# Squares taken from the PSUM bank and two normalisations moved from ScalarE to VectorE, in a two-layer decoder on eight cores

## The chip, the cores and the metric

One Trainium2 chip; the program runs on all 8 of its cores, each with its own four batches (two pairs). The metric is the time of the slowest core in device microseconds, as the median of several executions. Engines are named as in the profile: PE (TensorE), DVE (VectorE), ACT (ScalarE), POOL (GpSimd), SP (SyncE, which here only issues DMAs).

## The reference, cut to what matters

```python
x = x + _L0_xattn_ref(_layernorm(x), ctx, ctx, Wq, Wk, Wv, Wo, bo, g)   # linear attention, dim 64
x = x + _L0_ffn_ref(_layernorm(x), A, B, Wr, br)                         # routed low-rank FFN: the "y" step
x = x + _L1_xattn_ref(_layernorm(x), ctx, Wq, Wk, Wv, Wo, qn_w, kn_w)    # 32 heads, 8 key groups: "z" feeds it
x = x + _L1_ffn_ref(_layernorm(x), w_q, scales)

# end of _L0_xattn_ref
out = jnp.einsum('bcn,oc->bon', out, Wo) + bo[None, :, None]
norm = jnp.maximum(jnp.sqrt(jnp.sum(out * out, axis=1, keepdims=True)), 1e-12)
return out / norm * g * np.sqrt(DIM)

def _layernorm(x, axis=-1, eps=1e-05):
    m = jnp.mean(x, axis=axis, keepdims=True)
    v = jnp.var(x, axis=axis, keepdims=True)
    return (x - m) / jnp.sqrt(v + eps)
```

x is 32 x 64 x 512; a core holds it as two pairs of 128 rows x 512.

## The kernel before, in words

Each engine runs a list of named steps written out by hand in the tables PE_ORDER, ACT_ORDER, POOL_ORDER and DVE_ORDER; a step name with numbers (context_project:2.0) is a function of that name called with these arguments. An engine takes its steps strictly in that order, and each step waits on semaphores for what it reads or overwrites. So a step that waits holds everything behind it on its engine.

Four parts share the engines. The first layer's linear attention for pairs 0 and 1 (project, exponentials, transposes, context, mix, output). The context of the second layer, groups 0 to 7: context_project on PE, context_evacuate and context_keys on ACT, context_values and context_scale on DVE, context_root on POOL, with the weights split into a high part on ACT (weights) and a low part on POOL (weights, L1032). Then, for each pair, the chain between the layers, and from about 86 us on the second layer's 16 attention steps, which fill the rest of the program.

The chain between the layers, for pair p, in the order of its data: output (PE, L475, bank op) → store_output (ACT, L797, obuf = bank + bias) → square (ACT, L803, sq = obuf squared) → sum_squares (PE, L487) → bound_sum (DVE) → inverse_norm (POOL, L1005) → widen (ACT, L810) → widen_norm (PE, L495) → first_residual (DVE, L1176 to L1182: scale, add to x, statistics in ymom) → y_root (POOL, L220 to L223: add, power, two products, for scale and bias) → normalise_y (ACT, L817) → transpose_y (PE, L503) → copy_y → router_and_low → router_logits → router_exp → scale_low → transpose_low → copy_low → ffn_output (PE, L524) → second_residual (DVE, L1204 to L1208) → z_root (POOL) → normalise_z (ACT, L843) → transpose_z (PE, L530) → z_high, z_low. Pair 0 goes through it from 50 to 83 us, pair 1 from 80 to 114 us.

What waits for a part of this chain and isn't in it: context_project:2.0 on PE writes bank op again, and waits for o_stored, which store_output:0 gives. context_keys:3 and 5 on PE wait for context_scale of the same group on DVE. On POOL, behind y_root:1 stands weights:7, and behind z_root:1 stand context_root:6 and 7, query_root:0, key_root:0 and kq_low:1.0 to 1.3; query_root:0 (L1045, q_r) is what scale_queries:0 (DVE, L1276, qs) and then transpose_queries:0 (PE, L620) wait for, and kq_low:1.3 is what queries:1 waits for. SP issues the loads of the second layer's output weights, and behind them the key and query weights of group 1, when both pairs' ymom are there.

Of the kernel before, what the change touches and what calls it, by code (L numbers as in the profile page):

```python
# [97 lines left out]
    exp_q:1.3 copy_q:1.1.1 normalise_y:0 copy_k:1.3.0 copy_k:1.3.1 copy_y:0 weights:5 kq_high:0.3 context_keys:3  # L98
    copy_g:1 router_exp:0 copy_q:1.2.0 copy_q:1.2.1 copy_low:0 copy_q:1.3.0 copy_q:1.3.1 context_evacuate:4
    weights:6 normalise_z:0 store_output:1 square:1 z_high:0 context_keys:4 widen:1 context_evacuate:5 weights:7  # L100
    normalise_y:1 evacuate:0 copy_y:1 router_exp:1 square_queries:0 copy_low:1 context_keys:5 context_evacuate:6
    context_evacuate:7 kq_high:1.0 kq_high:1.1 wo_high:0.0 kq_high:1.2 kq_high:1.3 normalise_z:1 copy_queries:0
    copy_keys:0 wo_high:0.1 wo_high:0.2 context_keys:6 context_keys:7 exp_scores:0 z_high:1 evacuate:1 wo_high:0.3
# [12 lines left out]
    kq_high:6.2 attended_high:7 square_queries:11 probs_high:8 evacuate:12 copy_queries:10 kq_high:6.3 copy_keys:10
    wo_high:5.0 wo_high:5.1 copy_queries:11 attended_high:8 kq_high:7.0 kq_high:7.1 square_queries:12 exp_scores:10
    evacuate:13 copy_keys:11 probs_high:9 kq_high:7.2 copy_keys:12 probs_high:10 attended_high:9 kq_high:7.3
    wo_high:5.2 square_queries:13 copy_queries:12 wo_high:5.3 exp_scores:11 attended_high:10 evacuate:14
    copy_keys:13 wo_high:6.0 copy_queries:13 wo_high:6.1 exp_scores:12 evacuate:15 square_queries:14 probs_high:11  # L120
    wo_high:6.2 wo_high:6.3 exp_scores:13 attended_high:11 square_queries:15 copy_queries:14 copy_keys:14
    probs_high:12 f1_high:0 wo_high:7.0 attended_high:12 wo_high:7.1 wo_high:7.2 probs_high:13 copy_keys:15
    copy_queries:15 exp_scores:14 attended_high:13 wo_high:7.3 probs_high:14 f1_high:1 exp_scores:15
    attended_high:14 probs_high:15 f1_high:2 attended_high:15 u_high:0 f1_high:3 u_high:1
# [24 lines left out]
    context_scale:2 sum_q:1.2 max_q:1.3 subtract_q:1.3 first_residual:0 context_values:3 context_scale:3  # L149
    reciprocal_q:1.2 sum_q:1.3 reciprocal_q:1.3 router_logits:0 scale_low:0 scale_mix:1 second_residual:0  # L150
    context_values:4 context_scale:4 bound_sum:1 z_low:0 first_residual:1 context_values:5 context_scale:5
    router_logits:1 scale_low:1 second_residual:1 sum_queries:0 context_values:6 context_values:7 scale_queries:0
    values_low:0 context_scale:6 context_scale:7 scale_keys:0 max_scores:0 reciprocal_probs:0 values_low:1 z_low:1
    scale_keys:1 wo_low:0.0 wo_low:0.1 sum_queries:1 probs_low:0 scale_queries:1 values_low:2 scale_keys:2
    wo_low:0.2 wo_low:0.3 wo_low:1.0 sum_queries:2 scale_queries:2 attended_low:0 values_low:3 max_scores:1
    sum_queries:3 scale_queries:3 reciprocal_probs:1 scale_keys:3 max_scores:2 values_low:4 wo_low:1.1 wo_low:1.2
# [76 lines left out]
def decoder(nc, S, const, memory, dram, out):  # L233
# [12 lines left out]
    zn = yn  # L246
# [1337 lines left out]
```

## Time and profile before

| | us |
|---|---|
| median of 3 runs (all: 278.21, 278.85, 293.36) | 278.85 |
| the profiled execution's own time | 277.42 |
| its span on the slowest core, 7 (all cores 273.8 to 275.1) | 275.1 |
| PE busy, share of the span | 258.0, 94% |
| ACT busy | 187.8, 68% |
| DVE busy | 171.1, 62% |
| POOL busy | 159.5, 58% |

The span runs from the first to the last instruction of a core; 2.3 us of the execution's time lie around it. The mean granted TensorE clock of the eight cores is 0.981 to 0.994 of full speed. PE's records are pipelined, so a busy PE is not PE at its peak. Times in the trace count from the start of the span.

### The profile page before, as it was taken

The page shows a single profiled execution, that of the slowest core. Times are in us where ns is not written, and L with a number is a line of the kernel's source. Part 1 is how long each engine was busy: PE and PEld are TensorE (multiplying, and loading weights), DVE is VectorE, ACT ScalarE, POOL GpSimd, SP SyncE. Part 2 cuts the span into 40 slices and gives each one's busy share as a digit, 9 for nine tenths or more (in the row PEclk, how much of TensorE's full clock was granted, in tenths as well). Part 3 has the DMA queues.
Part 4 walks back from the last instruction along what each step waited for, and adds up shares of the span by engine and source line. Part 5 has one row for each costly group of instructions (what it writes and reads, how often), then busy time and mean ns, then how long its engine had stood idle before and what let it go on. Part 6 is the DMA issues. An engine that isn't in the chain of part 4 may idle for free.

```text
span 275.1 us, 5113 instructions; the slowest of 8 cores (273.8 to 275.1 us)
## 1 busy us (share of the span) xinstructions
PE 258.0 (94%) x1716; PEld 213.1 (77%) x1716; DVE 171.1 (62%) x327; ACT 187.8 (68%) x503; POOL 159.5 (58%) x186
## 2 busy tenths in 40 slices
PE   5799999999999758879999999999999999999895
PEld 5467674689859547769888898898988889888773
DVE  0599898687345254654484577755775485878663
ACT  2378889797975567738793887967676777687320
POOL 1106376586967459529879758689564961331650
PEclk9999999999999995979999999999999999999999
DMA  4999700000000850640473328533174103722002
GB/s 105 287 286 318 268 2 1 2 0 2 2 1 1 223 160 13 216 147 7 131 246 123 114 79 235 183 115 121 43 227 163 68 5 106 272 76 76 1 2 77
DMA packets 9530, 31.03 MB, mean 113 GB/s; under 512 B 1568, under 2 KB 1824, under 8 KB 9504
## 3 DMA queue, kind: packets, MB, share of 16 engines
q1 hardware_dynamic: 9216, 30.17, 35.2%
q10 hardware_dynamic: 288, 0.52, 0.7%
q8 instruction: 14, 0.23, 0.3%
q14 instruction: 12, 0.10, 0.1%
HBM read 30.17 MB, written 0.52 MB: 112 GB/s over the span
## 4 chain that ended last, share of the span: by engine, by line
PE 84%; DVE 4%; DMA 3%; POOL 3%; issue 2%; ACT 2%; SPq 0%; POOLq 0%; DVEq 0%
PE op L1376 6%; PE op L1378 6%; PE op L1377 6%; PE kp L634 5%; PE tqp L1376 5%; PE tqp L1378 5%; PE tqp L1377 5%; PE kp L620 3%; PE kp L406 3%; PE gmp L441 3%; DMA qT<-in_l_wo 3%; PE op L475 3%; PE op L564 3%; PE qp L395 2%; PE qp L1376 2%; PE gmp L1376 2%
## 5 line engine op out<-in xcount | busy, mean ns | idle before, releaser
L1038 POOL TENSOR_TENSOR l_wkq<-raw_kq,l_wkq 128x768 fp32r<-128x768 f32 x32 | 59.0, 1863 | 10.0 <-ACT l_wkq L885 10.0
L1376 PE MATMUL op<-l_wkq,latent_t 128*128 128x512 f32 x64 | 26.6, 415 | 2.5 <-DVE qs L1276 2.1
L885 ACT ACTIVATE l_wkq<-raw_kq 128x768 fp32r<-128x768 f32 x32 | 25.7, 849 | 2.5 <-DMA raw_kq<-in_l_w 2.5
L1063 POOL TENSOR_TENSOR p_norm<-p_exp,prec 128x512 f32<-128x512 f32 x16 | 16.6, 1040 | 18.1 <-DVE prec L1291 14.6
L1376 PE MATMUL tqp<-l_wo,oT 128*128 128x512 f32 x64 | 26.2, 410 | 0.1
L1378 PE MATMUL op<-l_wkq,latent_t 128*128 128x512 f32 x64 | 25.7, 401 | 0.0
L1377 PE MATMUL op<-l_wkq,latent_t 128*128 128x512 f32 x64 | 25.6, 400 | 0.0
L1378 PE MATMUL tqp<-l_wo,oT 128*128 128x512 f32 x64 | 25.2, 393 | 0.0
L1377 PE MATMUL tqp<-l_wo,oT 128*128 128x512 f32 x64 | 25.0, 391 | 0.0
L940 ACT ACTIVATE p_exp<-kp,bias 128x128 f32<-128x128 f32 x64 | 22.7, 376 | 2.6 <-DVE bias L1284 2.6
L998 POOL TENSOR_TENSOR qn<-qn,qrec 128x1024 f32<-128x1024 f32 x8 | 15.1, 1902 | 10.0 <-DVE qrec L1144 9.9
L1376 PE MATMUL gmp<-l_wkq,latent_t 128*128 128x256 f32 x64 | 19.2, 300 | 0.0
L1377 PE MATMUL gmp<-l_wkq,latent_t 128*128 128x256 f32 x64 | 18.0, 281 | 0.0
L1378 PE MATMUL gmp<-l_wkq,latent_t 128*128 128x256 f32 x64 | 17.9, 280 | 0.0
L1045 POOL TENSOR_TENSOR q_r<-q_ms,consts 128x4 f32<-128x4 f32 x16 | 16.8, 1049 | 1.3
L1269 DVE TENSOR_REDUCE q_ss<-q_sq 128x4 f32<-128x512 f32 x16 | 10.9, 681 | 10.5 <-ACT q_sq L913 10.5
L1276 DVE TENSOR_TENSOR qs<-op,q_r 128x512 f32<-128x512 f32 x16 | 11.0, 689 | 9.8 <-POOL q_r L1045 9.7
L1284 DVE TENSOR_REDUCE bias<-kp 128x4 f32<-128x512 f32 x16 | 11.0, 685 | 9.0 <-PE kp L634 8.9
L913 ACT ACTIVATE q_sq<-op 128x512 f32<-128x512 f32 x16 | 9.6, 598 | 9.7 <-PE op L1378 9.6
L1376 PEld LDWEIGHTS op<-l_wkq,latent_t 128*128 128x128 f32 x64 | 12.2, 190 | 5.1 <-issue 2.9
L1296 DVE TENSOR_TENSOR pT<-qp,pT 128x512 fp32r<-128x512 f32 x16 | 11.0, 687 | 6.1 <-ACT pT L948 6.0
L1378 PEld LDWEIGHTS op<-l_wkq,latent_t 128*128 128x128 f32 x64 | 12.3, 192 | 2.9
(257 smaller groups left out, 794.9 us busy)
## 6 DMA issues: line engine op xcount, KB each, us to landing
raw_kq<-in_l_w SPq DMA_DIRECT2D x16, 768.0 KB, 5.6
raw_kv<-in_l_w SPq DMA_DIRECT2D x8, 512.0 KB, 13.6
obuf<-in_l_w SPq DMA_DIRECT2D x8, 512.0 KB, 4.3
raw_wo<-in_l_w SPq DMA_DIRECT2D x8, 512.0 KB, 4.2
raw_kq<-in_f_wq SPq DMA_DIRECT2D x3, 256.0 KB, 5.7
raw_kq<-in_f_sc SPq DMA_DIRECT2D x3, 256.0 KB, 6.1
cn<-in_ctx SPq DMA_DIRECT2D x2, 256.0 KB, 6.6
xres<-in_x SPq DMA_DIRECT2D x2, 256.0 KB, 7.1
```

The source lines that it names most:

```text
L634: mm = nc.tensor.matmul(sp_[:, at:at + P], qT[:, b, half * P:(half + 1) * P], keys(i, b), start=True, stop=True)
L885: nc.scalar.activation(kq(group, 0, q * KQ_PIECE, KQ_PIECE), raw_piece(raw_kq, q, KQ_PIECE), ACT.Copy).then_inc(S["kq_high"], 1)
L940: last = nc.scalar.activation(pe_[:, a, :], sp_[:, a * P:(a + 1) * P], ACT.Exp, bias=bias[:, a:a + 1], accum_out=psum_[:, a:a + 1])
L998: nc.gpsimd.tensor_tensor(heads(qn[:, :, j, :]), heads(qn[:, :, j, :]), spread(qrec[:, p, :, j, :], L0_DH), ALU.mult).then_inc(S["q_norm"], 1)
L1038: nc.gpsimd.tensor_tensor(kq(group, 1, q * KQ_PIECE, KQ_PIECE), raw_piece(raw_kq, q, KQ_PIECE), plain(kq(group, 0, q * KQ_PIECE, KQ_PIECE) ...
L1045: return nc.gpsimd.tensor_tensor(root[:], mean[:], consts[:, 0:n], ALU.pow)
L1063: nc.gpsimd.tensor_tensor(pn[:], pe_[:], spread(prec[:], P), ALU.mult).then_inc(S["p_normed"], 1)
L1276: nc.vector.tensor_tensor(qs[:].rearrange("p (h d) -> p h d", h=GROUP), qp.rearrange("p (h d) -> p h d", h=GROUP), spread(q_r[:], P), ALU. ...
L1284: nc.vector.tensor_reduce(bias[:], sp_.rearrange("p (a k) -> p a k", a=4), AX.X, ALU.max, negate=True).then_inc(S["bias_ready"], 1)
L1376: nc.tensor.matmul(out, stationary[0], moving[0], start=first, stop=False)
L1377: nc.tensor.matmul(out, stationary[0], moving[1], start=False, stop=False)
L1378: return nc.tensor.matmul(out, stationary[1], moving[0], start=False, stop=last)
```

## The change

For the first-layer output the order of two ACT steps is turned round. square now reads bank op and adds the bias itself, without waiting for obuf; store_output follows it and also waits for it. For pair 0 the step weights:3 stands between the two, as before. first_residual, which reads obuf, now waits for o_stored.

normalise_y and normalise_z leave ACT for DVE. There they stand directly behind first_residual and second_residual, as one tensor_scalar each, (x - mean) * r, where the mean is read from ymom or zmom; the bias column is no longer needed, so y_root and z_root on POOL have two instructions in place of four (inverse_deviation). The rewriting of ymom and zmom now waits for the normalised tile. PE's and POOL's tables, and all other rows of ACT's and DVE's, are as before.

```diff
-    copy_q:0.3.0 copy_q:0.3.1 exp_q:1.0 exp_q:1.1 exp_k:1.2.0 exp_k:1.2.1 store_output:0 weights:3 square:0
+    copy_q:0.3.0 copy_q:0.3.1 exp_q:1.0 exp_q:1.1 exp_k:1.2.0 exp_k:1.2.1 square:0 weights:3 store_output:0
...
+def inverse_deviation(nc, chain, mom, r, consts):
+
+    chain.link(nc.gpsimd.tensor_tensor(r[:, 0:1], mom[:, 1:2], consts[:, LN_COL:LN_COL + 1], ALU.add))
+    return nc.gpsimd.tensor_tensor(r[:, 1:2], r[:, 0:1], consts[:, 0:1], ALU.pow)
...
             def store_output(p):
 
+                act.wait_ge(S["sq_done"], p + 1)
+                nc.scalar.activation(pair_of(obuf, p), op0, ACT.Identity, bias=bo[:]).then_inc(S["o_stored"], 1)
+
+            def square(p):
+
                 if p == 0:
                     act.wait_ge(S["f_in"], 80)
                 act.wait_ge(S["o_done"], p + 1)
-                nc.scalar.activation(pair_of(obuf, p), op0, ACT.Identity, bias=bo[:]).then_inc(S["o_stored"], 1)
-
-            def square(p):
-
-                act.wait_ge(S["o_stored"], p + 1)
                 at_least(act, S["ss_done"], p)
-                nc.scalar.activation(sq[:], pair_of(obuf, p), ACT.Square).then_inc(S["sq_done"], 1)
+                nc.scalar.activation(sq[:], op0, ACT.Square, bias=bo[:]).then_inc(S["sq_done"], 1)
...
-                nc.scalar.activation(yn[:], pair_of(xres, p), ACT.Identity, bias=yr[:, 2:3],
-                                     scale=yr[:, 1:2]).then_inc(S["yn_ready"], 1)
...
                 at_least(pool, S["yn_ready"], p)
-                inverse_root(nc, chain, ymom, yr, consts).then_inc(S["yr_ready"], 1)
+                inverse_deviation(nc, chain, ymom, yr, consts).then_inc(S["yr_ready"], 1)
...
+                dve.wait_ge(S["o_stored"], p + 1)
                 dve.wait_ge(S["rp_done"], p + 1)
...
-                at_least(dve, S["yr_ready"], p)
+                at_least(dve, S["yn_ready"], p)
...
+            def normalise_y(p):
+
+                dve.wait_ge(S["yr_ready"], p + 1)
+                at_least(dve, S["zt_done"], p)
+                nc.vector.tensor_scalar(yn[:], pair_of(xres, p), ymom[:, 0:1], yr[:, 1:2], ALU.subtract,
+                                        ALU.mult).then_inc(S["yn_ready"], 1)
```

How instructions stand on the engines, at three places. ACT at pair 0's output, before:

```order
L797 ACTIVATE obuf<-op,l_bo 128x512
L790 ACTIVATE kv_high<-raw_kv 128x1024
L803 ACTIVATE sq<-obuf 128x512
L768 ACTIVATE kexp,ksum<-kp,knmax 128x512 x2
L746 ACTIVATE kT<-tkp 128x512
L746 ACTIVATE kT<-tqp 128x512
L870 ACTIVATE context_ks,context_ss<-op 128x128 x2
```

and now:

```order
L809 ACTIVATE sq<-op,l_bo 128x512
L796 ACTIVATE kv_high<-raw_kv 128x1024
L801 ACTIVATE obuf<-op,l_bo 128x512
L774 ACTIVATE kexp,ksum<-kp,knmax 128x512 x2
L752 ACTIVATE kT<-tkp 128x512
L752 ACTIVATE kT<-tqp 128x512
L862 ACTIVATE context_ks,context_ss<-op 128x128 x2
```

The store to obuf, which frees bank op, and the square have changed places around the weight copy kv_high. DVE behind pair 0's first residual (ymom is its last result), before:

```order
L1179 BN_STATS ystats<-xres 128x6
L1181 MEMSET spare 128x1
L1182 BN_AGGR ymom<-ystats 128x2
L1228 TENSOR_TENSOR v_first<-op,v_first 64x2x128 x2
L1238 TENSOR_TENSOR context_ks<-op,context_r 128x256
L1144 RECIPROCAL qrec<-qsum 128x2x8
L1138 TENSOR_REDUCE qsum<-qn 128x2x8
```

and now:

```order
L1172 BN_STATS ystats<-xres 128x6
L1174 MEMSET spare 128x1
L1175 BN_AGGR ymom<-ystats 128x2
L1181 TENSOR_SCALAR normalised<-xres,ymom,yr 128x512
L1235 TENSOR_TENSOR v_first<-op,v_first 64x2x128 x2
L1245 TENSOR_TENSOR context_ks<-op,context_r 128x256
L1136 RECIPROCAL qrec<-qsum 128x2x8
L1130 TENSOR_REDUCE qsum<-qn 128x2x8
```

The normalisation stands ahead of group 3's context values (v_first), of its context_scale (context_ks) and of reciprocal_q:1.2 (qrec). POOL from pair 1's y_root to query_root:0, before:

```order
L220 TENSOR_TENSOR yr<-ymom,consts 128x1
L221 TENSOR_TENSOR yr<-yr,consts 128x1
L222 TENSOR_TENSOR yr<-ymom,yr 128x1
L223 TENSOR_TENSOR yr<-yr,consts 128x1
L1032 TENSOR_TENSOR kv_low<-raw_kv,kv_high 128x1024
L220 TENSOR_TENSOR zr<-zmom,consts 128x1
L221 TENSOR_TENSOR zr<-zr,consts 128x1
L222 TENSOR_TENSOR zr<-zmom,zr 128x1
L223 TENSOR_TENSOR zr<-zr,consts 128x1
L1023 TENSOR_TENSOR context_ms<-context_ss,consts 128x2
L1026 TENSOR_TENSOR context_r<-context_ms,consts 128x2
L1023 TENSOR_TENSOR context_ms<-context_ss,consts 128x2
```

and now:

```order
L221 TENSOR_TENSOR yr<-ymom,consts 128x1
L222 TENSOR_TENSOR yr<-yr,consts 128x1
L1024 TENSOR_TENSOR kv_low<-raw_kv,kv_high 128x1024
L221 TENSOR_TENSOR zr<-zmom,consts 128x1
L222 TENSOR_TENSOR zr<-zr,consts 128x1
L1015 TENSOR_TENSOR context_ms<-context_ss,consts 128x2
L1018 TENSOR_TENSOR context_r<-context_ms,consts 128x2
L1015 TENSOR_TENSOR context_ms<-context_ss,consts 128x2
```

The two products of each root (the writes of yr and zr that follow the power) are gone, so the weight split kv_low follows directly behind the power that the normalisation on DVE waits for.

## Rows read from the trace of the kernel before

**Rows 1.** Windows of core 7, busy us (instructions) by engine, then clock, DMA share, GB/s.

```profile
core 7: us, PE busy (x) PEld busy (x) DVE busy (x) ACT busy (x) POOL busy (x), PEclk, DMA share, GB/s
50.00:90.00 40.00, 40.00 (x359) 33.58 (x356) 22.30 (x49) 30.61 (x68) 30.28 (x31) 1.00 0.01 2
103.00:109.00 6.00, 4.75 (x20) 4.00 (x21) 2.19 (x6) 5.07 (x10) 5.92 (x6) 0.50 0.01 1
```

**Rows 2.** The page's chain that ended last, by engine.

```profile
PE 84%; DVE 4%; DMA 3%; POOL 3%; issue 2%; ACT 2%; SPq 0%; POOLq 0%; DVEq 0%
```

**Rows 3.** Timeline of ACT, pair 0's output: start us, us, instruction, [idle before <- releaser].

```profile
50.59 0.69 ACT L797 ACTIVATE obuf<-op,l_bo 128x512 f32<-128x512 f32 x1 [1.52 <-PE op L475]
51.67 1.06 ACT L790 ACTIVATE kv_high<-raw_kv 128x1024 fp32r<-128x1024 f32 x1 [0.40 <-PE kp L406]
52.64 0.62 ACT L803 ACTIVATE sq<-obuf 128x512 f32<-128x512 f32 x1
```

**Rows 4.** Timeline of PE, first product of context_project:2.0.

```profile
52.32 0.36 PE L1376 MATMUL op<-kv_high,kv_low 128*128 128x256 f32 x1
```

**Rows 5.** Timelines of POOL, DVE and PE around pair 0's y_root and z_root.

```profile
66.96 0.56 POOL L221 TENSOR_TENSOR yr<-yr,consts 128x1 f32<-128x1 f32 x1
66.51 0.86 DVE L1228 TENSOR_TENSOR v_first<-op,v_first 64x256 fp32r<-64x256 f32 x2 [1.23 <-ACT v_first L874]
67.46 0.42 DVE L1238 TENSOR_TENSOR context_ks<-op,context_r 128x256 f32<-128x256 f32 x1
69.01 0.38 PE L537 MATMUL op<-ident,context_ks 128*128 128x128 f32 x2
78.14 0.19 POOL L220 TENSOR_TENSOR zr<-zmom,consts 128x1 f32<-128x1 f32 x1 [2.17 <-DVE zmom L1208]
```

**Rows 6.** The new instruction's form, in the first layer's normalise: ns min/median/max.

```profile
L1100 DVE TENSOR_SCALAR xn<-xres,moments,rstd x2: 536/536/537, 10.8 to 33.2; 128x512 f32<-128x512 f32 x2
```

**Rows 7.** Timelines of POOL, ACT and PE at pair 1's y_root.

```profile
89.24 0.56 POOL L221 TENSOR_TENSOR yr<-yr,consts 128x1 f32<-128x1 f32 x1
90.14 0.19 POOL L223 TENSOR_TENSOR yr<-yr,consts 128x1 f32<-128x1 f32 x1
90.28 2.35 POOL L1032 TENSOR_TENSOR kv_low<-raw_kv,kv_high 128x1024 fp32r<-128x1024 f32 x1
90.37 0.81 ACT L817 ACTIVATE normalised<-xres,yr 128x512 f32<-128x512 f32 x1 [2.66 <-POOL yr L223]
91.24 0.66 PE L503 MATMUL tqp<-ident,normalised 128*128 128x128 f32 x4 [0.59 <-ACT normalised L817]
```

**Rows 8.** Timelines of POOL, DVE and PE at pair 1's z_root.

```profile
99.09 0.56 POOL L221 TENSOR_TENSOR zr<-zr,consts 128x1 f32<-128x1 f32 x1
100.13 0.19 POOL L1023 TENSOR_TENSOR context_ms<-context_ss,consts 128x2 f32<-128x2 f32 x1
102.30 1.01 POOL L1045 TENSOR_TENSOR q_r<-q_ms,consts 128x4 f32<-128x4 f32 x1
103.34 0.69 DVE L1276 TENSOR_TENSOR qs<-op,q_r 128x512 f32<-128x512 f32 x1 [1.10 <-POOL q_r L1045]
104.17 1.09 PE L620 MATMUL kp<-ident,qs 128*128 128x128 f32 x4 [4.28 <-DVE qs L1276]
```

**Rows 9.** POOL and DVE side by side, twice; and q_r's 16 durations (ns min/median/max).

```profile
L1045 POOL TENSOR_TENSOR q_r<-q_ms,consts x16: 1007/1016/1563, 102.3 to 242.7; 128x4 f32<-128x4 f32 x16
175.59 1.56 POOL L1045 TENSOR_TENSOR q_r<-q_ms,consts 128x4 f32<-128x4 f32 x1
175.59 0.68 DVE L1244 TENSOR_TENSOR l_wo<-raw_wo,l_wo 128x512 fp32r<-128x512 f32 x1
162.88 1.04 POOL L1063 TENSOR_TENSOR p_norm<-p_exp,prec 128x512 f32<-128x512 f32 x1 [1.06 <-DVE prec L1291]
163.70 0.77 DVE L1244 TENSOR_TENSOR l_wo<-raw_wo,l_wo 128x512 fp32r<-128x512 f32 x1
```

**Rows 10.** The chain at the same instruction: on core 0, then on core 7.

```profile
121.57 0.44 PE kp L620 x4
```

```profile
122.71 0.85 PE kp L620 x4
```

More of the change, by code:

```diff
@@ L99 @@
[L99 to L103, printed above, removed]
@@ L124 @@
-    attended_high:14 probs_high:15 f1_high:2 attended_high:15 u_high:0 f1_high:3 u_high:1
+    exp_q:1.3 copy_q:1.1.1 copy_k:1.3.0 copy_k:1.3.1 copy_y:0 weights:5 kq_high:0.3 context_keys:3 copy_g:1
+    router_exp:0 copy_q:1.2.0 copy_q:1.2.1 copy_low:0 copy_q:1.3.0 copy_q:1.3.1 context_evacuate:4 weights:6
+    square:1 store_output:1 z_high:0 context_keys:4 widen:1 context_evacuate:5 weights:7 evacuate:0 copy_y:1
+    router_exp:1 square_queries:0 copy_low:1 context_keys:5 context_evacuate:6 context_evacuate:7 kq_high:1.0
@@ L148 @@
     reciprocal_q:1.0 reciprocal_q:1.1 max_k:1.3 bound_sum:0 subtract_q:1.2 context_values:2 reciprocal_k:1
[L149 to L156, printed above, removed]
-    scale_keys:4 reciprocal_probs:2 sum_queries:4 probs_low:1 wo_low:1.3 scale_queries:4 max_scores:3 add_output:0
@@ L173 @@
-    attended_low:11 values_low:15 wo_low:6.3 sum_queries:15 probs_low:12 scale_keys:15 add_output:11
-    scale_queries:15 attended_low:12 max_scores:14 probs_low:13 wo_low:7.0 wo_low:7.1 reciprocal_probs:14
-    add_output:12 attended_low:13 f1_weight:1 max_scores:15 probs_low:14 wo_low:7.2 f1_weight:2 wo_low:7.3
-    reciprocal_probs:15 add_output:13 attended_low:14 probs_low:15 add_output:14 f1_weight:3 attended_low:15
-    u_low:0 u_stats:0 add_output:15 u_stats:1 u_low:1 shift:0 shift:1 last_residual:0 last_residual:1
+    context_scale:2 sum_q:1.2 max_q:1.3 subtract_q:1.3 first_residual:0 normalise_y:0 context_values:3
@@ new lines @@
+    context_scale:3 reciprocal_q:1.2 sum_q:1.3 reciprocal_q:1.3 router_logits:0 scale_low:0 scale_mix:1
+    second_residual:0 normalise_z:0 context_values:4 context_scale:4 bound_sum:1 z_low:0 first_residual:1
+    normalise_y:1 context_values:5 context_scale:5 router_logits:1 scale_low:1 second_residual:1 normalise_z:1
+    sum_queries:0 context_values:6 context_values:7 scale_queries:0 values_low:0 context_scale:6 context_scale:7
+    scale_keys:0 max_scores:0 reciprocal_probs:0 values_low:1 z_low:1 scale_keys:1 wo_low:0.0 wo_low:0.1
@@ L837, in copy_low @@
                                      scale=FFN_HEADS * FFN_SCALING).then_inc(S["lt_copied"], 1)
-            def normalise_z(p):
-                act.wait_ge(S["zr_ready"], p + 1)
-                act.wait_ge(S["yt_done"], p + 1)
-                nc.scalar.activation(zn[:], pair_of(xres, p), ACT.Identity, bias=zr[:, 2:3],
-                                     scale=zr[:, 1:2]).then_inc(S["zn_ready"], 1)
             def z_high(p):
@@ L973, in _ @@
                 "store_output": store_output,
-                "square": square, "widen": widen, "normalise_y": normalise_y, "copy_y": copy_y, "router_exp": router_exp,
-                "copy_low": copy_low, "normalise_z": normalise_z, "z_high": z_high,
+                "square": square, "widen": widen, "copy_y": copy_y, "router_exp": router_exp,
+                "copy_low": copy_low, "z_high": z_high,
                 "context_evacuate": context_evacuate, "context_keys": context_keys,
```

101 lines of the change are left out of this document (57 added, 44 removed).

## The prediction

> **What bounds the kernel now.** I read the chain that ended last first: 84% of it is PE [rows 2], so any stretch in which PE is never idle passes a delay of PE on in full, and a faster helper engine gains nothing there. The windows by stage say where that is so: from 50 to 90 us PE is busy 40.00 of 40 us at full clock [rows 1]. Pair 0's whole chain between the layers lies in that stretch, and so do pair 1's output and squares. Only behind it is PE held up by the chain: 0.59 us ahead of pair 1's transpose_y [rows 7], and 4.28 us ahead of transpose_queries:0 [rows 8]. So what the change can win is won at pair 1's two normalisations, and what it delays for pair 0 counts at once. The executions' own figures: the profiled one took 277.42 us with a span of 275.1 on core 7; the median of the runs is 278.85. The sum below is made against 277.42.
>
> **1. Store behind square, pair 0.** The store used to free bank op at 50.59 + 0.69 = 51.28 us; PE began context_project:2.0, which writes op, at 52.32, held by PE's own work and not by the store [rows 3, 4]. Now the square takes the store's place, the weight copy stays at 51.67, since it waits for PE's kp and not for its neighbour, and the store stands where the square stood, at 52.64. It ends at 52.64 + 0.69 = 53.33, and PE starts about 0.06 us later, the distance from the end of ACT's normalisation to PE's start at 90.37 + 0.81 and 91.24 [rows 7]. That is 53.39 in place of 52.32: **+1.07 us** on a PE that has no idle time to take it up. The early square buys nothing for pair 0, because sum_squares:0 stands behind context_project:2 on PE. Nor does it for pair 1: there sum_squares:1 stands behind context_project:5.0 and transpose_z:0 in a PE without idle time. The square from PSUM with a bias costs what the store does, 0.69 against 0.62; no one waits for the 0.07.
>
> **2. normalise_y:0 on DVE.** All of pair 0 now runs 1.07 us late. The power of y_root:0 ends at 66.96 + 0.56 + 1.07 = 68.59 [rows 5]; DVE follows a POOL power 0.03 to 0.04 us later (102.30 + 1.01 to 103.34, [rows 8]), and the new instruction lasts 0.54 us, as its twin does in the first layer [rows 6]: 68.63 to 69.17. Until then DVE stands, and behind it wait context_values:3, context_scale:3 and reciprocal_q:1.2. The next instruction on such an engine starts some 0.09 us ahead of an end (ACT's 51.67 + 1.06 against 52.64, [rows 3]), so context_values:3 at 69.08; context_scale:3 follows 0.95 later (66.51 to 67.46) and lasts 0.42 [rows 5]: 70.45. PE sees a DVE result 0.14 us after its end (103.34 + 0.69 to 104.17, [rows 8]), so context_keys:3 starts at 70.59 in place of 69.01 + 1.07 = 70.08: **+0.51 us**. The normalised tile itself is there before PE asks for it. reciprocal_q:1.2 comes some 2.5 us late, and with it the two normalise_q on POOL; but POOL was idle for 2.17 us ahead of z_root:0 at 78.14, which itself moves 1.58 later, so a delay of up to 3.7 us ends there [rows 5]. normalise_z:0 has no one waiting: transpose_z:0 stands in the full stretch. SP's loads behind ymom of both pairs move along with the chain that uses them.
>
> **3. y_root:1 and normalise_y:1.** Here the two removed POOL products are worth 90.37 less (89.24 + 0.56 + 0.04 = 89.84) = 0.53 us, and the instruction is 0.81 less 0.54 = 0.27 us shorter [rows 6, 7]. Taken alone the tile would be ready at 90.38, and PE, free at 91.24 less 0.59 = 90.65, would start there or some hundredths earlier: -0.6 us. But POOL's next instruction now is the 2.35 us weight split, whose two inputs are in SBUF, and as it starts 0.05 us ahead of the end of what precedes it (90.14 + 0.19 against 90.28), it starts at 89.75, before DVE gets its signal [rows 7]. What the two engines do to each other when they read SBUF together is in [rows 9]. At 175.59 POOL's q_r and DVE's wo_low, which has two SBUF inputs, start at once; q_r takes 1.56 us where the median is 1.02, so it was held for 0.54 of DVE's 0.68 us, until 0.13 us ahead of DVE's end. At 163.70 it is the other way round: DVE's wo_low meets a POOL instruction that ends at 163.92, and takes 0.77 in place of 0.68, as if it had begun 0.13 us ahead of POOL's end. Both fit one rule, in which who comes second stands until the first is nearly done. Both show it for a DVE instruction with two SBUF inputs, and the new one has one; yet it handles 512 elements in 0.54 us where the two-input form takes 0.69 [rows 6, 8], so its elements pass faster, and I take it for one that uses the same second way into SBUF. Then normalise_y:1 stands until 89.75 + 2.35 - 0.13 = 91.97, ends at 92.51, and PE's transpose_y:1 starts at 92.65 in place of 91.24: **+1.41 us**. Its two bounds are -0.6 (no contention) and +1.41.
>
> The Trainium skill says this outright (SBUF — State Buffer, Who interferes with whom): VectorE and GpSimd share one pair of ports as an exclusive lock, a tensor_scalar in a two-port mode takes it, whoever issues first has it for the whole instruction and the other blocks fully. By that rule the sum has +1.41 here, without it -0.6; rows 9 agree with it but for the last 0.13 us.
>
> A second figure of the skill would shorten the new instruction (VectorE: DVE Perf Modes, The TRN2 errata): 58 + 512/2 cycles at 0.96 GHz, an estimate of 0.33 us. Rows 6 have 0.54 for the same form, and go into the sum.
>
> **4. z_root:1 and normalise_z:1.** POOL's queue behind z_root:1 is what PE's 4.28 us wait for: context_root:6 and 7, then query_root:0, whose power at 102.30 releases qs at 103.34 [rows 8]. Two products fewer let it start 0.53 us earlier (100.13 less 99.09 + 0.56 - 0.05). normalise_z:1 itself isn't what PE waits for, but it stands ahead of sum_queries:0 and two context_values on DVE: 0.54 more us there leave some 0.3 us of slack before q_r, by adding up their durations. It also meets context_root:6: DVE has the second way in until 0.13 ahead of its end, so POOL's second instruction of that root loses about 0.23 us. So **-0.30 us**, with the bounds -0.53 (no contention) and 0. ACT is rid of 0.8 us ahead of copy_queries:0, which PE's transpose then sets alone. kq_low:1.0 to 1.3 stand in the same POOL queue, so queries:1 moves with it. From there on all steps keep their distances.
>
> **Sum.** +1.07 + 0.51 + 1.41 - 0.30 = +2.69 us: 277.42 becomes 280.1. The three times of before that lie together, 277.42, 278.21 and 278.85, have the mean 278.2, and the same addition to that gives **280.9 us**, which is the forecast. By the median alone it would be 281.5. All of it is under the 2% (5.6 us) that a measurement of this kernel can tell from no change.
>
> **Rivals.** (A) *No contention for the new instruction.* For it: it has one SBUF input, and no row shows such a one beside a long POOL instruction. Against it: its rate. Then +1.07 + 0.51 - 0.6 - 0.53 = +0.45, that is 278.6.
>
> (B) *The clock falls behind the new stall.* PE would be idle 92.65 less 90.65 = 2.0 us at transpose_y:1, in place of 0.59. On core 7 the granted clock fell from 2.4 to 1.2 GHz after the 4.28 us wait, for the 6 us from 103 on [rows 1], and once more for some 2.5 us behind 120, which core 0 was spared: at the same instruction core 7 stands 1.14 us behind and takes 0.41 us longer [rows 10], though both had begun those products within 0.02 us of each other. So a short fall costs 1.1 to 1.6 us, which gives 282.0 to 282.5; it decides whether PE's wait ahead of transpose_y:1 comes near 2 us. A fall as long as that from 103 to 109, in which PE is never idle, would cost up to 3 us: +5.7, 283.9, and with a median at the upper end of before it is the case in which the kernel is slower by more than 2%. The 1.07 us stall at 52 us is nearer to the waits of 0.59 that left the clock at 1.00 than to those that didn't, and I charge nothing for it.
>
> (C) *Pair 0's delays don't count*, because the modelled ends of PE's records hide some slack in the full stretch, and A holds: -1.1 us, 277.1, faster than before. It is decided by whether context_project:2.0 starts at 53.4 and pair 1's products are on PE 1.6 us later than before. Against it: 359 products without a gap [rows 1].
>
> (D) *The square gains what it is meant to.* It would need PE to wait at sum_squares; at neither pair does it.
>
> **How the numbers follow.** Forecast 0.45, B with a short fall 0.20, with a long one 0.05, A 0.20, C 0.05, others within 2 us of the forecast 0.05. The range from 278.2 to 283.2 holds the forecast, the short falls and most of A; outside are C, the long fall and A on a fast day, some 0.15. Slower by over 2% needs the long fall: 0.05. Faster by over 2% has no case: 0.01. Within 2%: 0.94.
>
> **What would show it.** Step 1: on PE a gap of about 1.07 us ahead of context_project:2.0, released by ACT's obuf. Step 2: a gap of about 0.5 us ahead of context_keys:3, released by DVE's context_ks. Step 3: the new normalise_y:1 on DVE lasting over 2 us, or starting only when kv_low on POOL ends, and a wait of 2 us on PE at transpose_y:1; with 0.54 us and no wait, A is right. Step 4: the distance from the end of z_root:1's power to query_root:0 about 0.3 us shorter. The forecast is wrong if PE is held elsewhere for pair 0 (copy_y, the second transposes), if the falls of the clock move to another stage, or if POOL doesn't get to the weight split first.

## The result, and the profile after

| | us |
|---|---|
| changed kernel, six executions | 282.04, 283.72, 296.11, 296.27, 296.47, 297.58 (median 296.19) |
| kernel before, six executions beside them | 278.21, 278.39, 278.85, 279.12, 293.36, 294.34 (median 278.99) |
| ratio, changed to before | 1.0149, 95% interval 1.0099 to 1.0199 |
| profiled execution of the changed kernel | 282.04, span 279.8 on core 0 |

Both kernels have executions near 295 us, in which cores of one die of the chip (cores 0 to 3, or 4 to 7) run at a lower clock whatever the kernel; the ratio leaves them out, so it rests on two executions of the changed kernel and four of the one before. The change costs 1.5%, some 4 us, and the profiled pair differs by 4.62 us.

The page of the changed kernel, first the busy times, then the row of granted clocks in 40 slices, then the chain that ended last:

```profile
PE 260.0 (93%) x1716; PEld 214.8 (77%) x1716; DVE 175.2 (63%) x331; ACT 185.2 (66%) x499; POOL 158.6 (57%) x178
PEclk9999999999999986888999999999999999999999
PE 63%; DVE 5%; POOL 2%; issue 2%; ACT 1%; POOLq 0%; DVEq 0%
```

DVE's busy time is 4.1 us longer and ACT's 2.6 us shorter than before, which is the work that moved. In the row of clocks five slices from 98 to 133 us are below 9 (8, 6, 8, 8, 8), where before two were (5 from 103 us on, 7 from 117 us on). PE's 63% is not to be compared with the 84% of [rows 2]: the shares shown sum to 73%, since in this trace the chain could be followed back only to 72 us.

The spans by core, with the mean granted clock:

```profile
core 0: 279.8 us, clock 0.976
core 1: 276.3 us, clock 0.994
...
core 7: 279.2 us, clock 0.976
```

The same program takes 276.3 us on core 1 and 279.8 on core 0. That spread has to be explained apart from the sum.

**Pair 0's output**, timeline of ACT and PE on core 0 (start us, us, instruction, [idle before <- releaser]); it answers to [rows 3, 4]:

```profile
51.05 0.69 ACT L809 ACTIVATE sq<-op,l_bo 128x512 f32<-128x512 f32 x1 [1.52 <-PE op L481]
52.14 1.06 ACT L796 ACTIVATE kv_high<-raw_kv 128x1024 fp32r<-128x1024 f32 x1 [0.40 <-PE kp L412]
53.10 0.67 ACT L801 ACTIVATE obuf<-op,l_bo 128x512 f32<-128x512 f32 x1
53.83 0.38 PE L1384 MATMUL op<-kv_high,kv_low 128*128 128x256 f32 x1 [0.80 <-ACT obuf L801]
```

From ACT's first instruction on the bank to PE's product it was 52.32 - 50.59 = 1.73 us, and is 53.83 - 51.05 = 2.78: +1.05. Note that the profile calls the wait 0.80, not 1.05: the modelled end of PE's work ahead of it is late. A delay is read from distances between starts, and the bracket says only who released it.

**Pair 0's y_root and context_keys:3**, POOL, DVE and PE; it answers to the first four of [rows 5]:

```profile
68.53 0.56 POOL L222 TENSOR_TENSOR yr<-yr,consts 128x1 f32<-128x1 f32 x1
69.13 0.55 DVE L1181 TENSOR_SCALAR normalised<-xres,ymom,yr 128x512 f32<-128x512 f32 x1 [2.33 <-POOL yr L222]
70.66 0.42 DVE L1245 TENSOR_TENSOR context_ks<-op,context_r 128x256 f32<-128x256 f32 x1
71.14 0.33 PE L543 MATMUL op<-ident,context_ks 128*128 128x128 f32 x1 [0.40 <-DVE context_ks L1245]
```

From context_project:2.0 to context_keys:3: 69.01 - 52.32 = 16.69 us before, 71.14 - 53.83 = 17.31 now: +0.62.

**Pair 1's y_root**, the place of [rows 7]:

```profile
91.49 0.56 POOL L222 TENSOR_TENSOR yr<-yr,consts 128x1 f32<-128x1 f32 x1
92.02 2.35 POOL L1024 TENSOR_TENSOR kv_low<-raw_kv,kv_high 128x1024 fp32r<-128x1024 f32 x1
92.08 2.57 DVE L1181 TENSOR_SCALAR normalised<-xres,ymom,yr 128x512 f32<-128x512 f32 x1 [0.94 <-POOL yr L222]
94.71 0.66 PE L509 MATMUL tqp<-ident,normalised 128*128 128x128 f32 x4 [1.89 <-DVE normalised L1181]
```

The instruction that takes 0.55 us for pair 0 takes 2.57 for pair 1, from 0.06 us behind the start of POOL's weight split to 0.28 us behind its end. It is not idle in the records; the held time stands inside its duration. From context_keys:3 to transpose_y:1: 91.24 - 69.01 = 22.23 us before, 94.71 - 71.14 = 23.57 now: +1.34.

**Pair 1's z_root**, the place of [rows 8], on core 0:

```profile
104.66 0.55 DVE L1188 TENSOR_SCALAR normalised<-xres,zmom,zr 128x512 f32<-128x512 f32 x1 [0.94 <-POOL zr L222]
104.87 0.90 POOL L1018 TENSOR_TENSOR context_r<-context_ms,consts 128x2 f32<-128x2 f32 x1
106.01 0.70 POOL L1018 TENSOR_TENSOR context_r<-context_ms,consts 128x2 f32<-128x2 f32 x1
106.96 1.01 POOL L1037 TENSOR_TENSOR q_r<-q_ms,consts 128x4 f32<-128x4 f32 x1
108.84 1.09 PE L626 MATMUL kp<-ident,qs 128*128 128x128 f32 x4 [3.94 <-DVE qs L1283]
```

and PE's two ends of the same stretch on core 1:

```profile
94.64 0.66 PE L509 MATMUL tqp<-ident,normalised 128*128 128x128 f32 x4 [1.88 <-DVE normalised L1181]
...
107.25 0.99 PE L626 MATMUL kp<-ident,qs 128*128 128x128 f32 x4 [3.93 <-DVE qs L1283]
```

Here the roles are turned round: POOL's first power, which starts 0.21 us behind DVE, takes 0.90 where its twin takes 0.70. From transpose_y:1 to transpose_queries:0 it was 104.17 - 91.24 = 12.93 us before, and is 12.61 on core 1 (-0.32) but 14.13 on core 0 (+1.20). The windows say what parts them, first core 0, then core 1 (busy us and instructions by engine, then clock, DMA share, GB/s):

```profile
92.00:100.00 8.00, 5.43 (x29) 4.72 (x28) 4.68 (x8) 1.47 (x4) 2.37 (x2) 0.80 0.92 244
...
92.00:100.00 8.00, 5.07 (x34) 3.86 (x32) 4.68 (x8) 2.47 (x10) 2.30 (x1) 1.00 0.97 264
```

Behind the stall of 1.89 us the granted clock went from its level of 2.4 GHz down to 1.2 on core 0, and not on core 1 (mean 0.80 and 1.00 in this window); it did so on five of the eight cores (0.79 or 0.80 in this window), in each of them for 3.4 us of the trace. That is 14.13 - 12.61 = 1.52 us; the three cores without a fall take 12.61 or 12.62 us for the distance, the five with one 14.06 to 14.16.

The steps add up to the whole. Core 0 begins pair 0's output 0.46 us later than core 7 of before did, which is a difference between cores ahead of anything that the change touches; then 0.46 + 1.05 + 0.62 + 1.34 + 1.20 = 4.67, and the spans differ by 279.8 - 275.1 = 4.7. Behind transpose_queries:0 nothing is left: 275.1 - 104.17 = 170.93 us before, 279.8 - 108.84 = 170.96 now. Each of these two stretches holds one more fall of the clock, near 120 us before and near 124 us now; on a core without one it is 273.8 - 104.70 = 169.1 us before (core 0) and 276.3 - 107.25 = 169.05 now (core 1).

### The profile page after: what moved, and what is told of

Same layout as the page of the kernel before. It is cut to its first block, busy times and chain, and to the rows that moved or that the text cites. A ratio compares the mean times of both kernels' runs of the same rounds, so it can differ in the third digit from the quotient of the medians.

```text
span 279.8 us, 5106 instructions; the slowest of 8 cores (276.3 to 279.8 us)
## 1 busy us (share of the span) xinstructions
PE 260.0 (93%) x1716; PEld 214.8 (77%) x1716; DVE 175.2 (63%) x331; ACT 185.2 (66%) x499; POOL 158.6 (57%) x178
## 4 chain that ended last, share of the span: by engine, by line
PE 63%; DVE 5%; POOL 2%; issue 2%; ACT 1%; POOLq 0%; DVEq 0%
PE kp L640 5%; PE tqp L1384 5%; PE tqp L1386 5%; PE tqp L1385 5%; PE op L1384 5%; PE op L1386 5%; PE op L1385 5%; PE kp L626 3%; PE gmp L1384 2%; PE qp L652 2%; PE gmp L1386 2%; PE gmp L1385 2%; PE qp L1384 2%; PE qp L1386 2%; PE qp L1385 2%
```

## The experiments

**1. Is normalise_y:1 held by POOL?** The changed kernel, with the weight split waiting for the normalised tile:

```diff
                 pool.wait_ge(S["ckv_high"], group - WHOLE_GROUPS + 1)
+                if group == 7:
+                    pool.wait_ge(S["yn_ready"], 2)
```

> The changed kernel, with one wait more: POOL's weight split of group 7 (weights:7), which stood directly behind y_root:1, now waits until normalise_y:1 on DVE is done. Theory (the two engines share one way into SBUF, and who comes first has it nearly to its end): the second normalise_y on DVE lasts 0.54 us in place of 2.57, PE waits less than 0.1 us at transpose_y:1 in place of 1.9, and the kernel takes the kernel before + 0.45 us (ratio 1.002) where the clock stays. Rival (the instruction is slow there by itself, through its operands or its place behind the statistics): still near 2.5 us, and the ratio stays near 1.015.

Measured, on core 0:

```profile
90.70 0.54 DVE L1183 TENSOR_SCALAR normalised<-xres,ymom,yr 128x512 f32<-128x512 f32 x1 [0.94 <-POOL yr L222]
91.30 0.66 PE L509 MATMUL tqp<-ident,normalised 128*128 128x128 f32 x4
91.39 2.35 POOL L1026 TENSOR_TENSOR kv_low<-raw_kv,kv_high 128x1024 fp32r<-128x1024 f32 x1 [0.72 <-DVE normalised L1183]
```

Nothing about the instruction itself changed, and it takes 0.54 in place of 2.57 us; PE doesn't wait for it at all, and no core's clock falls between 92 and 100 us. Two executions took 278.06 and 278.19 us, where the kernel before beside them went from 276.73 to 278.43; two are too few for an interval.

**2. For how long does POOL have it?** The split of group 7 in two halves of 512 columns, again against the changed kernel:

```diff
+                for at in ([slice(0, 512), slice(512, 1024)] if group == 7 else [slice(0, 1024)]):
+                    last = nc.gpsimd.tensor_tensor(split_kv(group, 1)[:, at], raw_kv[group][:, at],
+                                                   plain(split_kv(group, 0)[:, at]), ALU.subtract)
+                last.then_inc(S["ckv_low"], 1)
```

> The changed kernel, with the same weight split of group 7 written as two instructions of 128x512 in place of one of 128x1024. Theory (the way is held per instruction, and the one that waits gets it at the next boundary): DVE's normalise_y:1 lasts about 1.2 - 0.1 + 0.54 = 1.6 us, and the second half on POOL is held up by 0.4 us and lasts about 1.7 in place of 1.3. Rival (POOL keeps the way as long as its queue has work): 2.6 us as before, both halves 1.3.

```profile
91.83 2.68 POOL L1025 TENSOR_TENSOR kv_low<-raw_kv,kv_high 128x512 fp32r<-128x512 f32 x2
91.90 1.49 DVE L1183 TENSOR_SCALAR normalised<-xres,ymom,yr 128x512 f32<-128x512 f32 x1 [0.94 <-POOL yr L222]
...
93.45 0.66 PE L509 MATMUL tqp<-ident,normalised 128*128 128x128 f32 x4 [0.80 <-DVE normalised L1183]
```

The two halves apart (ns min/median/max, starts of the first and the last):

```profile
L1025 POOL TENSOR_TENSOR kv_low<-raw_kv,kv_high x2: 1276/1362/1449, 91.8 to 93.1; 128x512 fp32r<-128x512 f32 x2
```

DVE ends at 93.39, 0.28 us behind the end of the first half at 93.11, just as it ended 0.28 us behind the whole: DVE gets in between the two halves. So the way into SBUF is given up per instruction. The pair takes 2.68 us where the whole took 2.35. About 0.2 of these 0.33 us is the cutting itself, since the first half, which nobody holds, takes 1.28 us, and only 1.45 - 1.28 = 0.17 us is what the second half waits for DVE; the expectation had 0.4 for that. PE's wait is 0.80, the clock falls on none of the eight cores, and the execution took 279.87 us.

**3. Is it the instruction's form?** normalise_y with an accumulator:

```diff
                 nc.vector.tensor_scalar(yn[:], pair_of(xres, p), ymom[:, 0:1], yr[:, 1:2], ALU.subtract,
-                                        ALU.mult).then_inc(S["yn_ready"], 1)
+                                        ALU.mult, accum_out=ssum[:, 0:1]).then_inc(S["yn_ready"], 1)
```

In this form the instruction writes other values into the y tile, and all that follows it computes from those, in the same shapes.

> The changed kernel, with normalise_y in another form: the same tensor_scalar, which also writes its accumulator to an unused column. 
```profile
92.16 2.36 POOL L1024 TENSOR_TENSOR kv_low<-raw_kv,kv_high 128x1024 fp32r<-128x1024 f32 x1
92.23 0.80 DVE L1181 TENSOR_SCALAR_CACHE_REDUCE normalised<-xres,ymom,yr 128x512 f32<-128x512 f32 x1 [0.94 <-POOL yr L222]
92.96 0.08 DVE L1181 DVE_READ_ACCUMULATOR normalised<-xres,ymom,yr 128x1 f32 x1
93.10 0.66 PE L509 MATMUL tqp<-ident,normalised 128*128 128x128 f32 x4
```

It starts 0.07 us behind the split, lasts 0.80 for both pairs (804 and 805 ns), and lengthens POOL's not at all. Same tile, same input, same neighbour: it is the form that decides. The one that passes 512 elements in 0.55 us is held, the slower one isn't; that the fast one needs a second way into SBUF is the reading that fits, and no row shows the ways themselves. The execution took 279.31 us.

**4. The normalisations without the new order of store and square:**

```diff
-    copy_q:0.3.0 copy_q:0.3.1 exp_q:1.0 exp_q:1.1 exp_k:1.2.0 exp_k:1.2.1 square:0 weights:3 store_output:0
+    copy_q:0.3.0 copy_q:0.3.1 exp_q:1.0 exp_q:1.1 exp_k:1.2.0 exp_k:1.2.1 store_output:0 weights:3 square:0
...
-                nc.scalar.activation(sq[:], op0, ACT.Square, bias=bo[:]).then_inc(S["sq_done"], 1)
+                nc.scalar.activation(sq[:], pair_of(obuf, p), ACT.Square).then_inc(S["sq_done"], 1)
```

> The changed kernel with the squares and stores as they were before: store_output first, then the square from obuf, in the old places. The normalisations stay on DVE. Theory (the store behind the square holds PE at context_project:2.0 for 1.07 us, and nothing is gained by the earlier square): PE has no wait there, and the kernel is 1.1 us faster than the changed one, about 1.6 us slower than before without a fall of the clock, 2.7 to 3.2 with one (ratio 1.006 to 1.011). Rival (the early square shortens the chain of pair 1): sum_squares:1 would come later than in the changed kernel and the gain would be under 0.5 us.

The ratio to the kernel before is 1.0144 (1.0106 to 1.0183). PE's first product on op starts 51.82 - 50.09 = 1.73 us behind ACT's first instruction on it, as before the change:

```profile
50.09 0.69 ACT L803 ACTIVATE obuf<-op,l_bo 128x512 f32<-128x512 f32 x1 [1.53 <-PE op L481]
...
51.82 0.36 PE L1384 MATMUL op<-kv_high,kv_low 128*128 128x256 f32 x1
```

The waits for the normalisations are all there (1.88 to 1.90 us at transpose_y:1 on every core), and behind that one the clock falls on four of eight cores, to a mean of 0.62 to 0.79 from 92 to 100 us. The waits alone, 0.62 + 1.34 - 0.32 = 1.64 us, would make a ratio of 1.006, so by this sum more than half of these 4 us is the clock.

The ratio is above the 1.006 to 1.011 that was expected, and no gain over the changed kernel's 1.0149 shows, though the 1.07 us ahead of context_project:2.0 is gone. The falls are longer here. Core 5, the slowest:

```profile
93.71 0.91 PE L509 MATMUL tqp<-ident,normalised 128*128 128x128 f32 x4 [1.88 <-DVE normalised L1181]
...
108.98 1.09 PE L626 MATMUL kp<-ident,qs 128*128 128x128 f32 x4 [3.94 <-DVE qs L1283]
```

That is 15.27 us from transpose_y:1 to transpose_queries:0, where cores with full clock take 12.61 or 12.62: 2.66 us lost. Core 3 loses 2.5 us and cores 4 and 6 lose 1.5 us, as the changed kernel's cores do.

**5. The new order of store and square alone**, in the kernel before (the edit is the first part of the change).

> The kernel before with the first part of the change alone: square from bank op, store behind it, normalisations as before on ACT. The theory that PE pays the store's delay in full: a gap of 1.0 to 1.1 us on PE ahead of context_project:2.0, released by ACT's obuf, nothing given back later, +1.05 us, a ratio of 1.004. The rival that the early square pays it back at sum_squares: no wait of PE there, and a ratio of 1.000 or below. As the stall of PE at transpose_y:1 stays at about 0.6 us, the granted clock should not fall behind it on any core.

```profile
50.27 0.69 ACT L803 ACTIVATE sq<-op,l_bo 128x512 f32<-128x512 f32 x1 [1.52 <-PE op L475]
...
52.32 0.67 ACT L795 ACTIVATE obuf<-op,l_bo 128x512 f32<-128x512 f32 x1
...
53.04 0.39 PE L1377 MATMUL op<-kv_high,kv_low 128*128 128x256 f32 x1 [0.79 <-ACT obuf L795]
```

53.04 - 50.27 = 2.77 us, +1.04; the ratio is 1.0044 (1.0029 to 1.0059), that is +1.2 us of 277.9, and the clock stays up from 92 to 100 us on all cores. What PE loses at one instruction in its full stretch arrives whole at the end.

**6. normalise_y:0 back on ACT**, the rest of the change as it is:

```diff
-    context_scale:2 sum_q:1.2 max_q:1.3 subtract_q:1.3 first_residual:0 normalise_y:0 context_values:3
+    context_scale:2 sum_q:1.2 max_q:1.3 subtract_q:1.3 first_residual:0 context_values:3
...
-                inverse_deviation(nc, chain, ymom, yr, consts).then_inc(S["yr_ready"], 1)
+                (inverse_deviation if p else inverse_root)(nc, chain, ymom, yr, consts).then_inc(S["yr_ready"], 1)
```

> The changed kernel with normalise_y:0 alone back on ACT with its bias column, and y_root:0 with four instructions. The theory of step 2: PE's gap of 0.4 us and the lateness ahead of context_keys:3 go, 0.5 to 0.6 us by core 0's starts, and the stalls of 1.0 us at context_project:2.0 and 1.9 us at transpose_y:1 stay. The rival, that context_keys:3 was late for the store's sake alone: the gap stays.

```profile
69.23 0.42 DVE L1252 TENSOR_TENSOR context_ks<-op,context_r 128x256 f32<-128x256 f32 x1
...
70.78 0.38 PE L543 MATMUL op<-ident,context_ks 128*128 128x128 f32 x2
```

DVE's result is there 1.13 us before PE starts. From context_project:2.0, which begins at 54.07, it is 16.71 us, against 16.69 before the change and 17.31 behind it. The other two waits stay, and the clock falls behind the second on four of eight cores. The execution took 282.72 us.

**7. Is it the stall that brings the clock down?** The kernel before, with two squares whose results nobody reads ahead of normalise_y:1 on ACT: a longer stall of PE, and no contention for SBUF.

```diff
                 at_least(act, S["zt_done"], p)
+                if p == 1:
+                    nc.scalar.activation(sq[:], pair_of(xres, p), ACT.Square)
+                    nc.scalar.activation(yn[:], pair_of(xres, p), ACT.Square).then_inc(S["extra"], 1)
+                    act.wait_ge(S["extra"], 1)
                 nc.scalar.activation(yn[:], pair_of(xres, p), ACT.Identity, bias=yr[:, 2:3],
```

> The kernel before, with two squares of 128x512 that nobody uses put on ACT ahead of normalise_y:1, so that PE's stall at transpose_y:1 grows from 0.6 to about 2 us without any contention for SBUF and with everything else as it was. The theory that the stall itself brings the clock down: on some cores, among them mostly the one that ends last, the granted clock falls to 1.2 GHz a few us behind it, and the kernel is slower by the 1.4 us of the stall and 1.1 to 1.6 us more, a ratio of 1.009 to 1.011 in all. The rival, that the falls come from something else in the changed kernel (more work on DVE, the contention): no fall between 90 and 100 us on any core, and +1.4 us alone, a ratio of 1.005.

The wait, on core 7 (1.78 to 1.80 us on all cores), 1.2 us longer than in [rows 7]:

```profile
92.62 0.66 PE L503 MATMUL tqp<-ident,normalised 128*128 128x128 f32 x4 [1.79 <-ACT normalised L821]
```

The windows of core 7:

```profile
86.00:90.00 4.00, 4.00 (x28) 3.59 (x27) 3.15 (x7) 1.88 (x5) 2.39 (x5) 1.00 0.01 2
90.00:94.00 4.00, 1.52 (x9) 0.81 (x7) 0.42 (x1) 3.25 (x8) 2.68 (x3) 0.90 1.02 253
94.00:98.00 4.00, 4.00 (x18) 4.00 (x19) 0.84 (x4) 0.88 (x3) 0.00 (x0) 0.50 0.94 283
```

Full clock, the stall, then 0.50. It falls so on core 7, which ends last (279.1 us) and loses 2.5 us by it up to transpose_queries:0, and for a shorter time on core 5, which loses 1.4; the six others keep 1.00 and end at 273.7 to 276.9. The ratio is 1.0094 (1.0060 to 1.0128), +2.6 us, of which the stall itself is 1.2. So neither DVE's extra work nor the contention is needed for the falls. Whether they make them more frequent is not shown: here 2 of 8 cores fall, in the three kernels with the contention 13 of 24. The counts over all these kernels, from the windows at 92 to 100 us: with a wait of 1.8 to 1.9 us at transpose_y:1 (the changed kernel, experiments 4, 6 and 7) 15 of 32 cores; with none to 0.8 us (the kernel before, experiments 1, 2, 3, 5, 8 and 9) none of 56. Which of the cores falls differs from execution to execution, but the time is that of the slowest of eight, and each of the four profiled executions with such a wait has at least two.

**8. The gain without the costs.** The changed kernel, with the store directly behind the square (square:0 store_output:0 weights:3), normalise_y:0 on ACT as in experiment 6, and the weight split waiting as in experiment 1.

> What of the change gained, without what it cost: square from the bank but the store directly behind it and ahead of weights:3, normalise_y:0 on ACT, the other three normalisations on DVE, and POOL's weights:7 waiting for normalise_y:1. Sum by the traces so far: no delay for pair 0, 0.6 to 0.7 us less at transpose_y:1, 0.3 less from there to transpose_queries:0: -1.0 us against the kernel before, a ratio of 0.996. The rival, that what pair 1 gains is given back (the weight split of group 7, now 0.6 us later on POOL, is late for someone, or the store directly behind the square delays weights:3 and with it a product): 1.000 or more.

```profile
90.30 0.55 DVE L1190 TENSOR_SCALAR normalised<-xres,ymom,yr 128x512 f32<-128x512 f32 x1 [0.94 <-POOL yr L222]
...
90.90 0.66 PE L509 MATMUL tqp<-ident,normalised 128*128 128x128 f32 x4
```

and on PE transpose_queries:0 and the later wait, behind which the fall of [rows 10] comes on some cores:

```profile
103.52 0.91 PE L626 MATMUL kp<-ident,qs 128*128 128x128 f32 x4 [3.97 <-DVE qs L1292]
...
117.37 0.47 PE L1393 MATMUL op<-l_wkq,latent_t 128*128 128x512 f32 x1 [1.65 <-DVE qs L1292]
```

The ratio is 0.9943 (0.9922 to 0.9964), -1.6 us: this one is faster than the kernel before and, by the two ratios, than the changed one by 2%. Its first product of context_project:2.0 starts at 52.67, so transpose_y:1 comes 90.90 - 52.67 = 38.23 us behind it, where it was 91.24 - 52.32 = 38.92: -0.69. From transpose_y:1 to transpose_queries:0 it is 103.52 - 90.90 = 12.62 us, the 12.61 of the changed kernel's core 1. With 12.93 before that is -0.31, and -1.0 in all, as expected; pair 0 loses nothing (52.67 - 50.94 = 1.73 us from ACT's first instruction on the bank to PE's product). For the other 0.6 us there is a likely cause, not a shown one. The later fall of the clock, near 120 us, which the prediction used as its measure of a short fall, is in five of eight cores in the profiled execution of before and in one of this kernel's, and a core that has it takes 1.3 to 2.1 us longer behind transpose_queries:0 (170.9 to 171.1 us against 169.0 to 169.6, in both kernels). The executions that the ratio compares agree with this: 49 of 96 cores of before have a mean granted clock of 0.982 or less, and 6 of 48 of this kernel's. No run takes that fall away alone.

**9. Does the early square gain anything?** The combined kernel with the old order of store and square.

> The combined kernel with output's two ACT steps as they were before the change (store first, square from obuf), the rest as there. The theory that the early square gains nothing, since PE has no idle time ahead of sum_squares: the same time as the combined one, a ratio to the kernel before of about 0.994, and the same distances on PE, within 0.1 us. The rival, that the early square carries a part of the gain: the stages up to transpose_y:1 are 0.3 us or more longer than in the combined kernel, and the ratio is 0.996 or above.

The ratio is 0.9957 (0.9925 to 0.9990), with an interval that overlaps that of the combined kernel. In the trace it is 90.81 - 52.63 = 38.18 us from context_project:2.0 to transpose_y:1 (38.23 in the combined kernel) and 103.42 - 90.81 = 12.61 us from there to transpose_queries:0 (12.62). The square from the bank is worth nothing here that these runs can tell.

**10. The other half of the contention.** The combined kernel with normalise_z:1 behind scale_queries:0:

```diff
-    normalise_y:1 context_values:5 context_scale:5 router_logits:1 scale_low:1 second_residual:1 normalise_z:1
-    sum_queries:0 context_values:6 context_values:7 scale_queries:0 values_low:0 context_scale:6 context_scale:7
+    normalise_y:1 context_values:5 context_scale:5 router_logits:1 scale_low:1 second_residual:1
+    sum_queries:0 context_values:6 context_values:7 scale_queries:0 normalise_z:1 values_low:0 context_scale:6 context_scale:7
```

> The combined kernel with normalise_z:1 two context_values and scale_queries:0 later in DVE's order, so that it no longer stands beside POOL's context_root:6. The theory of step 4, that the missing part of the 0.53 us is lost to SBUF's shared way: context_root:6's power lasts 0.70 in place of 0.90 us, and PE's wait ahead of transpose_queries:0 is 0.2 us shorter, 3.75 in place of 3.97; normalise_z:1 is still done before transpose_z:1 asks for it. A ratio to the kernel before of 0.993 to 0.994. The rival, that the power is long for another reason, or that normalise_z:1 now holds up key_root:0 instead: the same 3.97, or a wait at transpose_z:1.

```profile
99.10 0.70 POOL L1025 TENSOR_TENSOR context_r<-context_ms,consts 128x2 f32<-128x2 f32 x1
...
102.73 0.54 DVE L1197 TENSOR_SCALAR normalised<-xres,zmom,zr 128x512 f32<-128x512 f32 x1
102.85 7.53 POOL L1039 TENSOR_TENSOR l_wkq<-raw_kq,l_wkq 128x768 fp32r<-128x768 f32 x4
102.96 1.08 PE L626 MATMUL kp<-ident,qs 128*128 128x128 f32 x4 [3.84 <-DVE qs L1292]
```

The first power is back at 0.70 and PE's wait is 0.13 us shorter, where 0.2 was expected. But the normalisation now meets kq_low, whose four pieces take 7.53 us in place of 7.21, and queries:1 waits for those: it starts 110.52 - 90.44 = 20.08 us behind transpose_y:1, in the combined kernel 110.77 - 90.90 = 19.87. So the hold was moved to a place where it costs 0.2 us more than it gives back. The ratio, expected at 0.993 to 0.994, is 0.9987 (0.9969 to 1.0005), no better than the kernel before and 1.2 us behind the combined one. The other 1.0 us isn't shown by these rows; 16 of 64 cores have a mean granted clock of 0.982 or less in the executions compared, against 6 of 48.

## Why the prediction was right or wrong

It said 280.9 us, 278.2 to 283.2, and no change beyond 2%. The ratio puts the change within 2%, at some 4.1 us where the forecast added 2.69; the two executions that it rests on took 282.04 and 283.72, above the forecast, and the second above the range. By its steps:

- **Store behind square**, +1.07: +1.05, and alone +1.04 (experiment 5). Released by obuf, as said.
- **normalise_y:0**, +0.51: +0.62, and gone when that one step goes back (experiment 6). The size is a tenth short: I let context_values:3 start 0.09 us ahead of the new instruction's end; with 0.95 from it to context_scale:3, as in [rows 5], it starts at 70.66 - 0.95 = 69.71, 0.03 behind the end at 69.68.
- **normalise_y:1**, +1.41: +1.34. Rival A, no contention, is out by experiments 1 to 3. The rule of the Trainium skill that was weighed (SBUF — State Buffer, Who interferes with whom) is borne out in both directions: 2.57 in place of 0.55 us on DVE, 0.90 in place of 0.70 on POOL. The measured hold ends before POOL's record does: 94.65 less 0.55 is 94.10, 0.27 us ahead of 94.37, where the prediction had 0.13. The instruction's own time, 0.54 in the sum, is 0.55.
- **z_root:1 and normalise_z:1**, -0.30: -0.32 on core 1. Of the 0.21 us that is missing from the -0.53 without contention, 0.20 is seen on POOL, whose power is 0.90 and goes to 0.70 without its neighbour; PE got 0.13 of it back (experiment 10).
- **The sum**, +2.69: 1.05 + 0.62 + 1.34 - 0.32 = +2.69. That it is right to the hundredth is luck, since the errors of up to 0.11 us cancel.
- **The clock**, charged at nothing in the forecast: this is the step that was wrong. Rival B's mechanism, with its condition (a wait near 2 us at transpose_y:1) and its price of 1.1 to 1.6 us, is what happened, at 1.52. That its 282.0 to 282.5 holds the profiled 282.04 is in part luck: the profiled pair is 2.69 + 1.52 us apart for these reasons, and 0.46 more because core 0 began pair 0's output later. The forecast itself had this wait at 2.0 us and still kept the clock up, at a chance of 0.45 against 0.25. It treated the fall as one outcome for the kernel; but the clock falls for each core by itself, and the slowest of eight is counted. It fell on 15 of 32 cores, and none of the four profiled executions with such a wait is without a fall. The longer fall, with a chance of 0.05 and a price of up to 3 us, isn't in the changed kernel's profile, but four of these 15 cores have it, at 2.5 to 2.8 us (experiments 4, 6 and 7). The rows that said so were there: of the fall near 120 the prediction itself notes that core 7 had it and core 0 was spared [rows 10].
- **Rivals C and D**: pair 0's delays counted in full, and the early square gained nothing (experiment 9).

What stays open is why the combined kernel gains 1.6 us where its waits give 1.0, and on which cores a stall of 1.8 to 1.9 us brings the clock down, and for how long. The time of the stall doesn't decide it: in the changed kernel the clock falls on core 0, whose transpose_y:1 starts at 94.71, and not on cores 1 and 2, at 94.64 and 94.72. Twelve of the 15 falls are on cores 4 to 7 and none on cores 1 and 2, but four executions are too few to call that a rule.

## What to carry to other kernels

A VectorE instruction that is moved directly behind a GpSimd result starts together with whatever GpSimd has next: if that is a long operation on SBUF, let it wait, or place the VectorE one where GpSimd is idle, and look at who it meets there. A stall of TensorE costs its own length and perhaps a spell at half clock; as the time is that of the slowest of eight cores, charge that spell even if only some of them have shown it. And an operation put ahead of the one that frees a bank costs its whole displacement when TensorE is full, even if the operation itself is free.

## What the runs showed of the hardware

- The form of a VectorE instruction decides whether it shares SBUF with GpSimd: tensor_scalar, 0.55 us alone, was held for 2.02 us; the same with an accumulator, 0.80 + 0.08 us, was held for nothing and held nobody. Under contention the slower form is the faster by 1.7 us.
- Held time appears as the duration of the held instruction, not as idle time: only the comparison with its own minimum shows it.
- Between two GpSimd instructions VectorE gets in: cutting a 2.35 us operation in two cut the hold from 2.02 to 0.94 us (1.49 less 0.55), at 0.33 us more on GpSimd, of which 0.17 is GpSimd's own wait for VectorE.
- TensorE's clock falls for each core by itself. Behind a wait of 1.8 to 1.9 us in otherwise full work the granted clock went from 2.4 to 1.2 GHz on 15 of 32 cores, at a cost of 1.3 to 1.6 us on eleven of them and 2.5 to 2.8 us on four; with waits of up to 0.8 us at the same place it did so on none of 56.
